# TensorE's six gather passes written as loops on registers, with smaller rings and one bank for a batch's weights

## The edit

- TensorE's programs of mlp, gat1, gat2, sage0, sage1 and sage2 become loops: four groups to a turn in mlp (the existing helper `slots`), a batch of eight groups in the attention passes, twelve groups in the sage passes. Tile and slot numbers are still loaded from SBUF, now at an address from the loop register; semaphore thresholds are computed from it too.
- The sage rings shrink from 13 to 12 groups, so that ring slot and ring semaphore are fixed within a turn.
- The attention passes use 8 one-hot buffers in place of 10.
- A batch's turned weights always use PSUM bank 2, in place of banks 2 and 3 in turn; turning them waits until all groups of the previous batch are weighed. Transposes and the small products act on all 128 rows in both attention passes.
- Some waits merge or gain a constant: mlp waits for two accumulations at a time, `self_read` starts one higher. The self terms of sage2 follow its groups 0 to 6 in place of every twelfth.

```diff
-RING_GROUPS = {"mlp": 12, "sage0": 13, "sage1": 13, "sage2": 13}
+RING_GROUPS = {"mlp": 12, "sage0": 12, "sage1": 12, "sage2": 12}
+SAGE_LOOP = 12
...
-        gat_onehots += [buf for tile in (w_run, s_run) for b in range(2) for buf in groups_in(tile[:, b, :])]
+        gat_onehots += [buf for b in range(2) for buf in groups_in(w_run[:, b, :])]
...
-            for g in range(NG + 2):
-                if g < NG:
-                    edge_products(g)
-                if g >= 2:
-                    sum_hidden(g - 2)
+            slots(pe, mlp_slot, 2)
...
                 def turn_weights(x):
                     pe.wait_ge(below_max_ready, batch_at + x + 1)
                     pe.wait_ge(weights_ready, batch_at + x + 1)
-                    if x >= 2:
-                        pe.wait_ge(weighed, at + (x - 1) * BATCH)
+                    if not early(x, 1):
+                        pe.wait_ge(weighed, at + x * BATCH)
                     for i in range(2):
-                        mm = pe.transpose(ps[:, 2 + x % 2, i * R:(i + 1) * R], weights_T[0:R, i, :], ident[0:R, 0:R])
+                        mm = pe.transpose(ps[:, 2, i * P:(i + 1) * P], weights_T[:, i, :], ident[:, :])
...
-                for q in range(NG + WEIGH):
-                    if q < NG:
-                        add_terms(q)
-                    for later, stage in stages.items():
-                        if q >= later and (q - later) % BATCH == 0 and (q - later) // BATCH < NK:
-                            stage((q - later) // BATCH)
-                    if q >= WEIGH:
-                        sum_weighted(q - WEIGH)
+                def slots_of_batch(x):
+
+                    for s in range(BATCH):
+                        if not isinstance(x, int) or x < NK:
+                            add_terms(x, s)
+                        if s < 4 and not early(x, 1) and (not isinstance(x, int) or x <= NK):
+                            (turn_logits, turn_ends, turn_carries, turn_weights)[s](x - 1)
+                        late = WEIGH // BATCH + (s < WEIGH % BATCH)
+                        if not early(x, late) and (not isinstance(x, int) or x - late < NK):
+                            sum_weighted(x - late, (s - WEIGH) % BATCH)
+
+                for x in range(2):
+                    slots_of_batch(x)
+                with pe.Fori(2, NK) as x:
+                    slots_of_batch(x)
+                for x in range(NK, NK + 2):
+                    slots_of_batch(x)
...
             def sum_pass(k):
-                for g in range(NG):
-                    b = g % 2
-                    tiles = step_ints(mybir.EngineType.PE, tile_i, g, NT - 1)
-                    slots_of = step_ints(mybir.EngineType.PE, slot_i["sage"], g, RING_GROUPS[k] * G - 1)
+                def sum_group(i, u):
+                    g = i * SAGE_LOOP + u
+                    tiles = step_values(mybir.EngineType.PE, tile_i, g, NT - 1)
+                    slots_of = step_values(mybir.EngineType.PE, slot_i["sage"], g, RING_GROUPS[k] * G - 1)
...
+                apart = 1 if k == "sage2" else 0
+                for u in range(apart * SAGE_LOOP):
+                    sum_group(0, u)
+                    if u < NPACK:
+                        row_self_term(u)
+                with pe.Fori(apart, loops) as i:
+                    for u in range(SAGE_LOOP):
+                        sum_group(i, u)
+                        if k == "sage0" and u % 6 == 5:
+                            column_self_term(i, u // 6)
+                for g in range(loops * SAGE_LOOP, NG):
+                    sum_group(loops, g - loops * SAGE_LOOP)
```

More of the change, by code:

```diff
@@ L178, in program @@
         gat_onehots = [buf for tile in (onehot, rows) for b in range(2) for buf in groups_in(tile[:, b])]
-        gat_onehots += [buf for tile in (w_run, s_run) for b in range(2) for buf in groups_in(tile[:, b, :])]
+        gat_onehots += [buf for b in range(2) for buf in groups_in(w_run[:, b, :])]
+        assert BATCH % len(gat_onehots) == 0 and SAGE_LOOP % len(sage_onehots) == 0
         def onehots_of(k):
@@ L656, in _, with edge_products, sum_hidden @@
               .then_inc(fill_done, 1)
-            def edge_products(g):
-                if g >= 2:
+            def edge_products(g, b):
+                if not early(g, 2):
                     pe.wait_ge(elu_ready, g - 1)
-                pe.wait_ge(ea_loaded[g % 2], 16 * G * (g // 2 + 1))
+                pe.wait_ge(ea_loaded[b], 16 * G * (half(g, b) + 1))
                 for j in range(G):
-                    mm = pe.matmul(pre(g % 2)[:, j, :], ea_sb[:, g % 2, j, :], weight("W1a", 1), start=True, stop=True)
+                    mm = pe.matmul(pre(b)[:, j, :], ea_sb[:, b, j, :], weight("W1a", 1), start=True, stop=True)
                 mm.then_inc(edge_product, 1)
-            def sum_hidden(g):
+            def sum_hidden(g, b):
                 pe.wait_ge(elu_ready, g + 1)
@@ L670, in sum_hidden, with mlp_slot @@
                 for j in range(G):
-                    if g:
-                        pe.wait_ge(accumulated, G * (g - 1) + j + 1)
-                    mm = pe.matmul(ps[:, 4 + j, 0:SUMS["mlp"]], onehot[:, g % 2, j, :], elus[:, g % 2, j, :],
+                    if not early(g, 1) and j % 2 == 0:
+                        pe.wait_ge(accumulated, G * (g - 1) + j + 2)
+                    mm = pe.matmul(ps[:, 4 + j, 0:SUMS["mlp"]], onehot[:, b, j, :], elus[:, b, j, :],
                                    start=True, stop=True)
                 mm.then_inc(summed, 1)
-            pe.wait_ge(read_by["dve"], fills_read(FIRST_FILL["mT"], "dve"))
-            for g in range(NG + 2):
-                if g < NG:
-                    edge_products(g)
-                if g >= 2:
-                    sum_hidden(g - 2)
+            def mlp_slot(g, b):
+                if has(g):
+                    edge_products(g, b)
+                if has(g, 2):
+                    sum_hidden(g - 2, b)
+            pe.wait_ge(read_by["dve"], fills_read(FIRST_FILL["mT"], "dve"))
+            slots(pe, mlp_slot, 2)
             pe.wait_ge(mean_ready, 1)
@@ L715, in attention_pass, with add_terms @@
                 pe.wait_ge(adst_ready, n + 1)
-                def add_terms(g):
-                    x, s = divmod(g, BATCH)
-                    tiles = step_ints(mybir.EngineType.PE, tile_i, g, NT - 1)
-                    pe.wait_ge(rel_ready, at + g + 1)
-                    if s == 0 and x:
+                def add_terms(x, s):
+                    tiles = step_values(mybir.EngineType.PE, tile_i, x * BATCH + s, NT - 1)
+                    pe.wait_ge(rel_ready, at + x * BATCH + s + 1)
+                    if s == 0 and not early(x, 1):
                         pe.wait_ge(terms_joined, batch_at + x)
@@ L725, in add_terms @@
                         at_j = (s * G + j) * 3 * heads
-                        mm = pe.matmul(ps[:, 0, at_j:at_j + 3 * heads], rel_T[:, g % 2, j * P:(j + 1) * P],
+                        mm = pe.matmul(ps[:, 0, at_j:at_j + 3 * heads], rel_T[:, s % 2, j * P:(j + 1) * P],
                                        adst[:, bass.ds(tiles[j], 1), 0:3 * heads].rearrange("p o h -> p (o h)"),
@@ L732, in turn_logits @@
                     pe.wait_ge(logits_ready, batch_at + x + 1)
-                    if x:
+                    if not early(x, 1):
                         pe.wait_ge(below_max_ready, batch_at + x)
-                    pe.transpose(ps[0:R, 1, 0:P], logits[:, 0:R], ident[:, :]).then_inc(logits_turned, 1)
+                    pe.transpose(ps[:, 1, 0:P], logits, ident[:, :]).then_inc(logits_turned, 1)
                 def turn_ends(x):
@@ L741, in turn_ends @@
                         mm = pe.matmul(ps[0:heads, 1, P + i * STEPS:P + (i + 1) * STEPS],
-                                       row_ends[0:R, i * heads:(i + 1) * heads], step_of_row[0:R, :],
+                                       row_ends[:, i * heads:(i + 1) * heads], step_of_row,
                                        start=True, stop=True)
@@ L749, in turn_carries @@
                     for i in range(2):
-                        mm = pe.matmul(ps[0:R, 1, 2 * P + i:2 * P + i + 1],
-                                       carries_spread[0:heads, i * R:(i + 1) * R], ones[0:heads, 0:1],
+                        mm = pe.matmul(ps[:, 1, 2 * P + i:2 * P + i + 1],
+                                       carries_spread[0:heads, i * P:(i + 1) * P], ones[0:heads, 0:1],
                                        start=True, stop=True)
-                    if x:
+                    if not early(x, 1):
                         pe.wait_ge(carry_scaled, n * (NK - 1) + x)
@@ L767, in turn_weights, with sum_weighted @@
                     mm.then_inc(weights_turned, 1)
-                def sum_weighted(g):
+                def sum_weighted(x, s):
+                    g = x * BATCH + s
                     pe.wait_ge(weighed, at + g + 1)
                     pe.wait_ge(onehot_ready, base[k] + g + 1)
-                    if g >= 2:
```

(56 more changed lines are left out.)

1 line of the change is left out of this document (removed).

## The program it belongs to

```python
x = layernorm(x + L0(x))   # h = elu([x[src], edge_attr] @ W1a + b1a) @ W1b + b1b; segment mean; two dense layers
x = layernorm(x + L1(x))   # attention twice (4 heads, then 1):
                           #   e = leaky_relu(a_src[src] + a_dst[dst], 0.2); p = exp(e - segment_max(e)[dst])
                           #   out = segment_sum(h[src] * p / denom[dst]) + bias
x = layernorm(x + L2(x))   # three times: agg = segment_sum(h[src], dst) * inv_deg; relu(h @ Ws + agg @ Wn + b)
x = layernorm(x + L3(x))   # softmax per destination and feature of x[src] + edge_attr, weighted sum, dense layer
```

## Baseline

| | before |
|---|---|
| median of 3 runs | 5115.63 us (5114.42 to 5118.4) |
| the profiled execution, its own time | 5120.45 us |
| the profiled execution, its span | 5118.6 us |
| TensorE matmuls busy | 2602.1 us (51%) |
| GpSimd busy | 2746.6 us (54%) |
| VectorE busy | 2126.9 us (42%) |
| ScalarE busy | 2087.4 us (41%) |
| chain that ended last: "another core or an unknown queue" | 23% of the span |
| chain that ended last: "issue" | 19% of the span |
| GpSimd's indirect gathers of the sage passes (line 532) | 1173, 947 ns median each |
| GpSimd idle before line 532 (mlp and sage passes): "issue" | 426.3 us, 1394 times |
| GpSimd idle before line 532 (mlp and sage passes): "remote" | 197.3 us, 91 times |
| packets in the two queues of kind "instruction" | 94 (1.54 MB) and 119 (0.97 MB) |

### Profiler output for the unedited kernel

The page is one execution under the profiler, slowest core; times in us unless marked ns, Lnnn a source line. Parts: engine busy times, 40 slices in busy tenths (PEclk is TensorE's granted clock), DMA queues, the critical chain, the costliest instruction groups (busy, mean ns, idle before and its releaser), DMA issues.

```text
span 5118.6 us, 53110 instructions
## 1 busy us (share of the span) xinstructions
PE 2602.1 (51%) x12670; PEld 2115.6 (41%) x12670; DVE 2126.9 (42%) x5069; ACT 2087.4 (41%) x4649; POOL 2746.6 (54%) x2818
## 2 busy tenths in 40 slices
PE   4766677043335133334444464565744443777775
PEld 3555554033334023334333343454533332555554
DVE  3666674044447034448000011111200003999999
ACT  1665664032324022324433342333143332777774
POOL 3455530655550755550666635666166664666661
PEclk7888898555556555555555576767855555999997
DMA  4344430222231322221111122333121112333331
GB/s 143 106 121 119 122 94 15 66 63 62 64 64 31 69 56 61 62 62 30 48 47 46 46 62 79 90 93 92 29 55 46 48 46 55 97 97 97 97 96 42
DMA packets 303591, 360.55 MB, mean 70 GB/s; under 512 B 71579, under 2 KB 244560, under 8 KB 303024
## 3 DMA queue, kind: packets, MB, share of 16 engines
q0 software_dynamic: 102496, 236.78, 18.0%
q1 hardware_dynamic: 198198, 116.08, 8.7%
q10 hardware_dynamic: 2684, 5.18, 0.3%
HBM read 340.45 MB, written 17.32 MB: 70 GB/s over the span
## 4 chain that ended last, share of the span: by engine, by line
DVE 24%; another core or an unknown queue 23%; issue 19%; PE 15%; POOL 12%; DVEq 4%; ACT 2%; DMA 1%; SPq 0%; ACTq 0%
POOL big L532 12%; DVE big L1292 7%; PE ps L664 4%; DVE y_sb L1292 2%; DVE w_run L1595 2%; PE ps L874 2%; DVEq L1292 2%; PE ps L775 1%; DVE y_sb L1538 1%; PE ps L869 1%; DVE h_sb L1320 1%; PE ps L602 1%; PE ps L673 1%; DVE big L1450 1%
## 5 line engine op out<-in xcount | busy, mean ns | idle before, releaser
L532 POOL DMA_INDIRECT big<-table_sage,src_block x1173 | 1110.2, 946 | 855.3 <-issue 325.9
L545 POOL DMA_INDIRECT big<-table_gat,src_idx x832 | 788.9, 948 | 806.7 <-DMA table_gat<-h_sb 290.9
L1292 DVE TENSOR_TENSOR big<-big,ps 128x257 f32 (+3 forms) x1664 | 586.6, 353 | 396.9 <-remote 207.6
L518 POOL DMA_INDIRECT rows<-table_pool,src_idx x416 | 475.9, 1144 | 272.3 <-PE ps L801 124.7
L532 POOL DMA_INDIRECT big<-table_mlp,src_block x391 | 370.8, 948 | 346.1 <-DVE ps L1312 182.9
L1060 ACT ACTIVATE rows<-iota,dst_rel 128x128 f32<-128x128 f32 x768 | 243.1, 387 | 336.1 <-remote 269.6
L664 PE MATMUL ps<-w_sb,ea_sb 128*128 128x256 f32 x832 | 260.6, 468 | 204.6 <-DVE h_sb L1320 104.1
L1292 DVE TENSOR_TENSOR y_sb<-y_sb,ps 128x128 f32 x416 | 119.4, 287 | 519.7 <-remote 381.7
L869 PE MATMUL ps<-big,rows 128*128 x864 | 214.0, 405 | 227.7 <-issue 148.5
L664 PEld LDWEIGHTS ps<-w_sb,ea_sb 128*128 128x128 f32 x832 | 182.3, 230 | 273.0 <-DVE h_sb L1320 127.7
L869 PEld LDWEIGHTS ps<-big,rows 128*128 128x128 f32 x864 | 184.5, 301 | 258.1 <-issue 257.1
(11 more groups left out here) (300 smaller groups left out, 6368.5 us busy)
## 6 DMA issues: line engine op xcount, KB each, us to landing
ea_sb<-in_ea_blocks SPq DMA_DIRECT2D x832, 64.0 KB
ea_sb<-rel_rows SPq DMA_DIRECT2D x208, 128.0 KB
big<-table_sage,src_block POOLq DMA_INDIRECT x1173
big<-table_gat,src_idx POOLq DMA_INDIRECT x832
big<-neg_rows SPq DMA_DIRECT2D x104, 128.0 KB
rows<-table_pool,src_idx POOLq DMA_INDIRECT x416
big<-table_mlp,src_block POOLq DMA_INDIRECT x391
w_sb<-in_wpack ACTq DMA_DIRECT2D x1, 2374.0 KB, 13.9
```

Of the source, the lines that this page charges most:

```text
L518: pool.indirect_dma_start(to[g % 2][:, j, 0:ROW[k]], None, table[k], bass.IndirectOffsetOnAxis(src_idx[:, step:step + 1], 0)).then_inc(loa ...
L532: pool.indirect_dma_start(ring[:, (block + RING_FIRST[k]) % (n * G), :], None, table[k], bass.IndirectOffsetOnAxis(src_block[:, block:bloc ...
L545: pool.indirect_dma_start(ring[:, step % GAT_RING, :], None, table[k], bass.IndirectOffsetOnAxis(src_idx[:, step:step + 1], 0))\
L1292: dve.tensor_tensor(to, to, bank_of(j), ALU.add).then_inc(accumulated, 1)
```

## Forecast, written ahead of the run

It took TensorE's program fetches to cause the stops, with GpSimd's gathers as the passes' floor. Gains of 100 us (mlp), 150 (sage) and 150 (attention) gave 5116 - 400 = 4716, rounded to 4720 us; range 4560 to 4960 us.

## Measured

New time over old: 1.0044, so close to no change.

The changed kernel takes 5139.64 us, the kernel before 5116.25 us beside it on the same chip: 1.0044 times, with a 95% interval of 1.0033 to 1.0055. It is slower by 0.44% (23 us), where 4720 us was forecast. The profiled execution after has a span of 5145.5 us against 5118.6.

A forecast was written before the change was run, and what follows sets the result against it.

The forecast's parts named there:

- The stops are TensorE fetching its program: Six rewritten passes: regular stops of all engines read as TensorE fetching its written-out program; loops should remove most.
- all of the 400 us: Whole forecast gain: 100 us in mlp, 150 us in three sage passes, perhaps 150 us in gat1 and gat2.
- the packets taken for TensorE's (119, on queue 14): One instruction queue's 119 packets, cited as support for reading the stops as TensorE fetching its program.
- A sage pass can go no faster than 391 x 1.25 us = 489 us: Sage passes: GpSimd's gathers as floor, against about 553 us taken.
- the 63 us of excess: Sage time above the gathers' floor, nearly all remote idle time (192 us over three passes); 150 us expected back.
- the floor of 520 us for an attention pass: gat1, gat2: gathers' floor 416 x 1.25 us, against 617 and 688 us; perhaps 150 us won in all.
- The pool pass, already a loop: Pool pass: only 0.99 us between slots, cited in support of loops removing most stops.
- 29 stops in 575 us of mlp, each worth 3.5 us: mlp: some 29 TensorE stops of about 3.5 us each, a gain of 100 us.
- Self terms behind groups 0 to 6: sage2: earlier place of the self terms; the prediction gives it no term.
- The costs of a ring of 12 groups, the single bank and the merged waits: Rewritten passes: shorter ring (lead of 4 in place of 5) and single weights bank cost little; merged waits not named.
- Register arithmetic and branches: Loops on TensorE: said to cost little, since TensorE idles 3 us of each 5 us sage group.
- The forecast's way to a slower kernel, at 5300 us: Loop bodies, above all sage1's, refetched each turn; stops stay, 600 groups pay some 0.3 us each; slower: chance 0.09.

## Looking back

### Why the prediction of 4720 us was wrong

**The main cause.** The kernel got 0.44% slower (5139.64 against 5116.25 us) because the stops that the loops were expected to remove are not made by TensorE's program, and two small costs came on top. One is the early place of sage2's self terms (the products with a node's own rows, now behind groups 0 to 6): in the kernel before, that alone gives 1.0028 times the time (5164.88 against 5150.11 us, 14.8 us). The other is the loops' own work: written out again, the changed kernel stands at 1.0025 in place of 1.0044, which is 0.0019 x 5116 = 10 us. Together 25 us, where 23 were measured. By other pairs of the measured kernels the self terms are worth 10 to 12 us and the loops 7 us; each of these differences is uncertain by about 7 us. With both taken back, the smaller rings, the 8 one-hot buffers and the single bank are left, and they stand at 1.0006 (0.9997 to 1.0015).

**"The stops are TensorE fetching its program".** The forecast read the regular stops of all engines so, and loops were to remove most of them. This step failed, and it carried all of the 400 us. It rested on two coincidences. The stops come at a regular number of matmuls, but they also come at a regular number of gathers: in mlp three groups are 12 gathers. And the packets taken for TensorE's (119, on queue 14) are not its: with the loops they stay at 119, while queue 8 falls from 94 packets (1.54 MB) to 31 (0.51 MB). In mlp TensorE's waits are 172.2 us before and 173.3 us after, with 10 packets of queue 8 between 170 and 720 us before and none after. Ten packets in 550 us can't be what stops TensorE once in about 20 us. The Trainium skill, page "Runtime: NRT & Kernel Launch", section "Instruction fetch mechanics", says that an engine's sequencer fetches the next 16 KiB block while it executes the current one and that crossing a block is mostly hidden. The measurement agrees for TensorE: 1.54 MB in 94 packets is 16.4 KB each, and leaving out 63 of them saves no time that can be seen.

**What makes the stops.** While GpSimd's gathers are issued 1.25 us apart, TensorE's semaphore signals (the increments that let other engines go on) come ever later, until GpSimd pauses because a ring or its buffers are full. In one stop of sage1 in the kernel before, the matmul that raises `summed`, the signal that frees buffers, ends at 3200.54 us, the signal is recorded at 3203.78 us, 2.2 us after GpSimd's last gather ended, and ScalarE, VectorE and GpSimd resume between 3203.81 and 3204.04 us. In mlp two signals whose matmuls end 1.74 us apart are recorded 0.1 us apart (484.58 and 484.68 us). Gathers land 2.2 to 2.5 us after their issue, in or out of a stop. How long the signals need after GpSimd falls silent depends on how many gathers went without a pause: 1.65 us after 8 (mlp), 2.2 after 12 (sage1), 2.8 after 16 (attention), 3.6 after 20 and 4.7 after 28 (sage2), 8.1 after 52 (the start of sage1 and sage2), which is 0.15 us for each gather more. The test: with three small GpSimd instructions behind each gather, so that gathers are 1.42 us apart, and TensorE's program left as it was, the kernel takes 4990.52 us against 5117.93 (0.9751), and GpSimd's waits in the mlp and sage passes for senders that weren't found, `summed` above all, fall from 197.3 to 18.1 us. With gathers 1.27 us apart the time doesn't change (1.0002), but after 28 gathers the signals need 4.4 us.

Two things limit this picture. Signals aren't only let through in a pause: in sage2 of the changed kernel, that of the first self term is recorded at 3772.24 us, 25 us after its matmul ended, while gathers go on every 1.25 us. And it isn't only TensorE: VectorE's signals are recorded 0.01 us after their instruction and ScalarE's mostly too, but in the first stretch of a sage pass ScalarE waits 5.11 us for a signal that it sends to itself. Here in sage2 of the kernel before:

```profile
3753.28 0.72 ACT L1064 ACTIVATE onehot<-onehot,ones 128x512 f32<-128x512 f32 x1 [5.11 <-remote]
```

What the signals stand behind, no run here shows.

**"A sage pass can go no faster than 391 x 1.25 us = 489 us".** The forecast took this as the floor of a sage pass and what lay above it as stops to be won back. It is wrong for the same reason. 1.25 us is GpSimd's issue, but the pauses come to about 0.16 us for each gather (after 28 of them GpSimd is idle for 4.96 us): an estimate of 1.41 us per gather, 391 x 1.41 = 551 us. Sage0 takes 552.4 us from its first gather to its last with gathers issued every 1.25 us, 551.2 us with 1.27 and 558.1 us with 1.42, so a faster issue wins nothing: the pass stood at its limit, and the 63 us of excess that was to be won in it was none. The same mistake is in the floor of 520 us for an attention pass (416 x 1.41 = 587 us; 650 to 653 measured, 612 to 617 with gathers 1.42 us apart). The pool pass, already a loop, was read as proof that a loop has no such stops. Its gathers are 699.6 / 415 = 1.69 us apart on average, which fits the pace as the cause as well; no run changed its pace.

**"29 stops in 575 us of mlp, each worth 3.5 us".** The count was right: TensorE's first matmuls of a group wait over 2.5 us 28 times in mlp in the kernel before, and 29 times in the changed kernel. The gain of 100 us for them was wrong, since none went away.

**Self terms behind groups 0 to 6.** The forecast put them at nothing without a reason. Each is a round trip from TensorE to VectorE and back over one PSUM bank. A sage pass starts with an empty ring (the buffers for gathered rows), so GpSimd issues a whole ring of 48 gathers (60 us) without a pause, and just there signals are at their latest: the first two round trips take 25 to 30 us each, TensorE can sum only one group between two of them, and GpSimd waits at the full ring for 24.20 us where it was 10.16 us. Behind every twelfth group the same round trips wait for nobody: with that alone put back, the gathers of the changed kernel's sage2 span 552.8 us in place of 569.4, and the whole kernel stands at 1.0020 in place of 1.0044.

**What was right.** The costs of a ring of 12 groups, the single bank and the merged waits were called little, and are nothing that can be measured. Register arithmetic and branches were called little too, and the loops' own work is 7 to 10 us; that it isn't zero decided the sign together with the self terms, since the gain was zero. The pass times place it in no single pass: against the written-out form, the passes are longer by 0.2 (sage0) to 3.8 us (sage2), and the pool pass, which is the same in both, by 2.0 us. The forecast's way to a slower kernel, at 5300 us, had the loop bodies fetched anew at each turn. Its first half held, since the stops stayed, but the fetches went down: a turn of sage1's loop executes about 555 instructions of TensorE, and between 3150 and 3600 us of the changed kernel queue 8 carries no packet, where the kernel before has 13.

**The size of the range.** 4560 to 4960 us allowed for no case in which the stops stay. A cause read from regular distances alone should have left one: of the two patterns that fitted the distances, only one had been looked for.

### What to carry to other kernels

When several engines resume together, look up when the matmul that signals them ended, and what fell silent just before they resumed; regular distances fit whatever else is regular in the loop. Where GpSimd gathers back to back and TensorE's signals gate the rest, a slower pace of gathers can be faster: here 1.42 us apart in place of 1.25 us gave 2.5%, 121 of the 127 us in mlp and the attention passes, and next to nothing in the sage passes. Before calling regular stops fetches of the program, count the packets of the instruction queues in the same stretch. Keep round trips between TensorE and another engine out of the first stretch of a pass, in which a prefetching engine runs without a pause.

### What the runs showed of the hardware that was not expected

- TensorE's signals are late while indirect gathers of 128 rows are issued every 1.25 us, by up to 8.1 us beyond the start of GpSimd's pause after 52 of them. At 1.42 us they are on time (0.01 us) for stretches of 10 to 45 us in sage2 and up to about 5 us late in between, but GpSimd waits for them no longer than 1.4 us at a time.
- While signals are late, TensorE also issues slowly: in the first stretch of sage2 of the kernel before, pairs of matmuls stand 2.80 us apart, where a whole group of eight otherwise takes 2.05 us. Timeline of TensorE there:

```profile
3786.90 0.77 PE L869 MATMUL ps<-big,ea_sb 128*128 x2 [2.03 <-issue]
3789.70 0.77 PE L869 MATMUL ps<-big,ea_sb 128*128 x2 [2.03 <-issue]
3792.50 0.77 PE L869 MATMUL ps<-big,ea_sb 128*128 x2 [2.03 <-issue]
3795.34 2.38 PE L869 MATMUL ps<-big,ea_sb 128*128 x8 [2.07 <-issue]
```

  The eight in a row at 3795.34 us come when GpSimd has been silent since 3787.8 us. ScalarE's waits of 5.11 us for its own signal fall in the same stretch. Whether all this is one cause or several stays open.
- A small GpSimd instruction of 0.14 us between two gathers costs 0.02 us, as it runs in the 0.30 us that are idle there anyway; three cost 0.16 us.
- A long written-out program of TensorE costs nothing here that a loop could give back: 1.03 MB less of program, and 7 to 10 us more. A loop body of about 555 instructions runs turn after turn without a fetch.
